# A two-layer graph convolution: the next graph's rows loaded into z early in a step and normalised in place

## Chip, cores and metric

One core of one Trainium2 chip runs the whole program. The metric is the device time of one execution in microseconds; of the kernel before, three executions were timed and their median counts.

## What is computed

The input `x` is 16 graphs of 512 nodes with 384 features in float32, `adj` holds 16 matrices of 512x512. The program runs an attention layer and then two graph-convolution layers, each part on a normalised copy of its input and added back to it. The change touches the convolution alone:

```python
def layer(h, params):
    wl, b_l, ws, b_s, wr, b_r, g, beta = params
    u = jnp.einsum('bid,bjd->bij', h, h) / temper
    a = jax.nn.softmax(u, axis=-1)
    delta = a * adjacency_matrix
    attn = delta / (jnp.sum(delta, axis=-1, keepdims=True) + 1e-10)
    hl, hs, hr = h @ wl.T + b_l, h @ ws.T + b_s, h @ wr.T + b_r
    ctx = (attn * upper) @ hl + diag_a[..., None] * hs + (attn * lower) @ hr
    o = (ctx - mean) / jnp.sqrt(var + LN_EPS) * g + beta
    return (jax.nn.relu(o), None)

x = x + attention(jnp.maximum(_layernorm(x, axis=-1), 0.0), ...)
h = jnp.maximum(_layernorm(x, axis=-1), 0.0)
x = x + two_layers(h, ...)
```

(The lines of the reference are shortened here.) The rows of x after the attention are called x1. They are used twice in the convolution: normalised, as the input of the first layer, and as they are, for the residual sum at the end.

## The kernel before

The attention phase writes x1 to memory. The convolution phase works on the 16 graphs in pairs. A pair has four **steps**: step 0 is the even graph's first layer, step 1 the odd graph's first, steps 2 and 3 the second layer of each. `walk` (L775) unrolls the first pair, loops over six pairs and unrolls the last. Every engine has its own instruction stream, written out by hand in the order of the calls; semaphores tie them together. e counts the steps from 0 to 31.

A step goes like this. A matrix that float32 matmuls need is held as a high and a low part, so that each product is three matmuls.

- PE (TensorE) computes the similarities (L977 to L982), then twelve **products**, number k = 0 to 11 (`projections`, L985): for each of four row blocks r the LEFT, RIGHT and SELF weights, nine 128x384 matmuls each (L990). Two PSUM banks take turns: product k waits until the bias of product k-2 has been added (L987). After products 4, 6, 8 and 10 it transposes a block of the weighted adjacency (`transpose_delta`, L1007). Then come four **mixes** (`mix`, L1023; mix 0 waits at L1014 for the low parts of the rows of seven products), and behind mix 0 the transposes of the next step's input z (`features`, L963, two thirds after mix 0, the last third after mix 1).
- DVE (VectorE) negates and weighs the similarities, then for every k adds the bias (`add_bias`, L1211), in k = 1, 2, 3, 5 takes a diagonal (L1197), in k = 1 to 4 does what is left of the step before (scale, residual L1262), and in k = 4, 6, 8, 10 splits off the low part of the transposed block (`split_weights`, L1216). After the products it finishes the mixes (L1229), with their statistics (L1236 to L1245) and scaling (L1256), and splits the features (L1164, L1168).
- ACT (ScalarE) copies the high part of each row product (L1094) as soon as its bias is added, and the high part of each transposed block (L1101), in the order of k.
- POOL (GpSimd) subtracts to get the low part of each of the eight LEFT/RIGHT row products (`split_rows` 0 to 7, L902, of products k = 0, 1, 3, 4, 6, 7, 9, 10), masks the diagonal blocks (`mask_diagonal` 0 to 3, L880, two instructions each) and computes powers: L858 for x1's rows, L887 for the mix.
- SP issues all DMAs in program order.

Steps 0 and 3 also prepare a new graph, since the step that follows them starts a first layer on x1: step 0 prepares the odd graph of the pair, step 3 the even graph of the next pair. These are **preparing steps**, 15 in all. In them DVE takes the statistics of the four row blocks of x1 (`stats_of_x`, L1142: two after product 7's bias, one each after 8 and 9), their moments (L1150) in k = 9, POOL makes the reciprocal deviation (`rstd_of_x`, L856 and L858) after `split_rows` 6, and DVE writes the four normalised blocks to `z` (`scale_x`, L1158) behind all of k = 11. `x1[q]` is one buffer per graph of the pair; it is read by the statistics, the scaling and, two steps of the same graph later, the residual (L1262). It is reloaded in four parts of 192 KB (L799) right behind the stores of the graph before.

## Time and profile before

| | |
|---|---|
| median of 3 executions | 2583.1 us |
| lowest, highest | 2570.97, 2586.84 us |
| span of the profiled execution | 2572.7 us |
| instructions | 59823 |
| PE busy | 2396.1 us, 93% of the span |
| DVE busy | 1871.4 us, 73% |
| ACT busy | 1422.0 us, 55% |
| POOL busy | 1049.5 us, 41% |

The span runs from the first to the last instruction of the one execution that was profiled; the page gives no other time for that execution. The shares are averages over both phases. The convolution fills about the second half of the span: its first input is scaled at 1266 us. A wait row says which engine stood idle, at which line, and who released it.

### The profile page before, as it was taken

The numbers are of one execution on the slowest core, as the hardware profiler recorded it, in microseconds if no ns is written. First come the engines' busy times: TensorE is split into PE (matmuls) and PEld (weight loads), VectorE is DVE, ScalarE is ACT, GpSimd is POOL, SyncE is SP. The second block draws the span as 40 slices with busy tenths as digits, with TensorE's granted clock in tenths as the row PEclk, the third lists the DMA queues.
The fourth block names the chain that finished last, engine by engine and source line by source line (L and its number), as shares of the span: only waits on it lengthen the run. The fifth ranks groups of instructions, "written<-read, shape, count | busy, mean of one in ns | idle before, by whom it ended". The sixth has DMA issues, their size and how long they took to land.

```text
span 2572.7 us, 59823 instructions
## 1 busy us (share of the span) xinstructions
PE 2396.1 (93%) x19446; PEld 2160.0 (84%) x19446; DVE 1871.4 (73%) x4503; ACT 1422.0 (55%) x3174; POOL 1049.5 (41%) x1085
## 2 busy tenths in 40 slices
PE   6788998999998999999799999999999999999998
PEld 5677786777777777778699999998999989999997
DVE  4877676777767677677677867778677776777866
ACT  4677786888877788888633233332333323334232
POOL 2222022222212222211155646556465564655646
PEclk9999999999999999999899999999999999999999
DMA  5354443554543565454401101011010110100100
GB/s 147 74 126 122 117 115 84 141 134 115 141 121 74 121 141 127 122 139 127 120 17 40 44 17 42 26 43 41 17 42 25 41 43 17 42 25 32 52 1 25
DMA packets 115246, 195.75 MB, mean 76 GB/s; under 512 B 18160, under 2 KB 55536, under 8 KB 114928
## 3 DMA queue, kind: packets, MB, share of 16 engines
q1 hardware_dynamic: 114928, 191.70, 28.8%
q8 instruction: 177, 2.90, 0.5%
q14 instruction: 141, 1.16, 0.1%
HBM read 65.80 MB, written 25.17 MB: 35 GB/s over the span
## 4 chain that ended last, share of the span: by engine, by line
PE 32%; POOL 7%; issue 6%; DVE 4%; ACT 1%; POOLq 0%; DVEq 0%; ACTq 0%
PE b_ps_rows L990 15%; PE b_ps_mixed L1023 10%; PE b_ps_u L977 4%; DVE b_z L1158 2%; PE b_ps_t L963 2%; POOL b_rows L902 2%; PE b_ps_t L1007 1%; POOL z_or_y L894 1%; POOL z_or_y L896 1%; POOL b_at_diag L880 1%; POOL b_rstd_m L887 1%; DVE adj_or_delta L1189 1%; POOL b_rstd_x L858 0%; PE b_ps_u L982 0%; ACT b_h_hi L1070 0%
## 5 line engine op out<-in xcount | busy, mean ns | idle before, releaser
L500 ACT ACTIVATE a_probs<-a_probs,a_neg_max 128x512 f32<-128x512 f32 x768 | 551.3, 719 | 144.0 <-DVE a_neg_max L616 142.5
L374 PE MATMUL a_ps_probs_t<-a_ident,a_probs 128*128 128x128 f32 x3072 | 467.9, 275 | 9.0 <-ACT a_probs_t L493 8.2
L374 PEld LDWEIGHTS a_ps_probs_t<-a_ident,a_probs 128*128 128x128 f32 x3072 | 383.7, 142 | 92.3 <-ACT a_probs_t L493 14.4
L990 PE MATMUL b_ps_rows<-b_w_hi,b_h_lo 128*128 128x384 f32 x1152 | 404.1, 351 | 8.8 <-DVE b_full L1211 7.6
L493 ACT ACTIVATE a_probs_t<-a_ps_probs_t 128x512 f32<-128x512 f32 x576 | 341.1, 592 | 112.4 <-PE a_ps_probs_t L374 103.2
L363 PE MATMUL a_ps_scores<-a_stack 128*128 128x512 f32 x768 | 342.9, 447 | 54.4 <-DVE a_neg_max L616 23.1
L990 PE MATMUL b_ps_rows<-b_w_hi,b_h_hi 128*128 128x384 f32 x1152 | 388.0, 337 | 0.0
L990 PE MATMUL b_ps_rows<-b_w_lo,b_h_hi 128*128 128x384 f32 x1152 | 387.9, 337 | 0.0
L902 POOL TENSOR_TENSOR b_rows<-b_full,b_rows 128x384 fp32r<-128x384 f32 x256 | 266.8, 1042 | 278.9 <-ACT b_rows L1094 277.5
L616 DVE CUSTOM_DVE_ANT_0 a_probs<-a_ps_scores,a_neg_adj_odd 128x512 f32<-128x512 f32 x384 | 262.3, 687 | 140.8 <-PE a_ps_scores L363 137.0
L616 DVE CUSTOM_DVE_ANT_0 a_probs<-a_ps_scores,neg_adj_or_x 128x512 f32<-128x512 f32 x384 | 262.7, 686 | 126.1 <-PE a_ps_scores L363 123.8
L1094 ACT ACTIVATE b_rows<-b_full 128x384 fp32r<-128x384 f32 x256 | 134.2, 524 | 325.3 <-DVE b_full L1211 325.3
L990 PEld LDWEIGHTS b_ps_rows<-b_w_hi,b_h_lo 128*128 128x128 f32 x1152 | 217.0, 188 | 15.5 <-DVE b_full L1211 12.4
L363 PEld LDWEIGHTS a_ps_scores<-a_stack 128*128 128x128 f32 x768 | 146.9, 191 | 97.6 <-issue 41.8
L1023 PE MATMUL b_ps_mixed<-b_rows,b_at 128*128 128x384 f32 x1152 | 228.3, 342 | 0.2 <-DVE b_w_lo L1135 0.2
L990 PEld LDWEIGHTS b_ps_rows<-b_w_lo,b_h_hi 128*128 128x128 f32 x1152 | 217.5, 189 | 0.0
L990 PEld LDWEIGHTS b_ps_rows<-b_w_hi,b_h_hi 128*128 128x128 f32 x1152 | 216.8, 188 | 0.0
L390 PE MATMUL a_ps_ctx<-a_probs_t,a_v 128*32 128x128 f32 x6144 | 209.9, 278 | 3.4 <-ACT a_probs_t L493 1.1
L1023 PEld LDWEIGHTS b_ps_mixed<-b_rows,b_at 128*128 128x128 f32 x1152 | 200.7, 189 | 0.5 <-DVE b_w_lo L1135 0.5
L887 POOL TENSOR_TENSOR b_rstd_m<-b_var_m,b_minus_half 128x1 f32<-128x1 f32 x128 | 93.2, 728 | 255.0 <-DVE b_var_m L1245 253.5
L880 POOL TENSOR_TENSOR b_at_diag<-b_at,b_masks 128x256 fp32r<-128x256 f32 x256 | 189.9, 763 | 6.8 <-DVE b_at L1216 5.8
L390 PEld LDWEIGHTS a_ps_ctx<-a_probs_t,a_v 128*32 128x32 f32 x6144 | 158.0, 110 | 39.5 <-issue 26.0
(143 smaller groups left out, 4842.1 us busy)
## 6 DMA issues: line engine op xcount, KB each, us to landing
a_stack<-a_qk_src SPq DMA_DIRECT2D x768, 128.0 KB, 2.6
adj_or_delta<-in_adj_dram SPq DMA_DIRECT2D x16, 1024.0 KB, 9.6
x_dram<-a_x SPq DMA_DIRECT2D x64, 192.0 KB, 2.0
out_dram<-z_or_y SPq DMA_DIRECT2D x64, 192.0 KB, 2.2
b_adj_even<-in_adj_dram SPq DMA_DIRECT2D x8, 1024.0 KB, 5.1
b_adj_odd<-in_adj_dram SPq DMA_DIRECT2D x8, 1024.0 KB, 7.1
x_or_own<-in_x_dram SPq DMA_DIRECT2D x8, 768.0 KB, 4.6
a_x_odd<-in_x_dram SPq DMA_DIRECT2D x8, 768.0 KB, 4.6
```

What stands on the lines that cost most here:

```text
L363: nc.tensor.matmul(ps_scores[n % 2][:, :], stack[:, h, 0, cols(r)], stack[:, h, 1, :], start=True, stop=True).then_inc(scores_mm, 1)
L374: last = nc.tensor.transpose(ps_probs_t[u % 2][:, cols(k)], probs[:, u % 4, cols(k)], ident[:, :])
L390: last = nc.tensor.matmul(ps_ctx[cols(j, HD), cols(r)], v_sb[:, vp, k, t * P + j * HD:t * P + (j + 1) * HD], probs_t[:, (HG * g + j) % 8, ...
L493: act.activation(probs_t[:, u % 8, :, :], ps_probs_t[u % 2][:, :].rearrange("p (k q) -> p k q", k=R), ACT.Copy).then_inc(pt_by_act, 1)
L500: act.activation(probs[:, n % 4, :], probs[:, n % 4, :], ACT.Exp, scale=-1.0, bias=neg_max[:, n:n + 1], accum_out=row_sum[:, par, r, h:h + ...
L616: nc.vector.tensor_tensor_reduce(out=probs[:, n % 4, :], in0=ps_scores[n % 2][:, :], in1=neg_adj[par][:, r], scale=1.0, scalar=3.0e38, op0 ...
L880: last = pool.tensor_tensor(at_diag[:, r, side, :, :], at[:, r, :, r, :].bitcast(F32), masks[:, side, :].unsqueeze(1).to_broadcast([P, 2, ...
L887: pool.tensor_tensor(rstd_m[:, r:r + 1], var_m[:, r:r + 1], minus_half[:, 0:1], ALU.pow).then_inc(rstd_ready, 1)
L902: pool.tensor_tensor(rows[:, m, 1, r, :], full[:, k % 4, :], rows[:, m, 0, r, :].bitcast(F32), ALU.subtract).then_inc(rows_lo, 1)
L990: last = nc.tensor.matmul(ps_rows[k % 2][:, 0:D], h_part[a][:, c, cols(r)], w_part[b][:, l, m, c, :], start=(c == 0 and n == 0), stop=(c = ...
L1023: last = nc.tensor.matmul(ps_mixed[r % 2][:, 0:D], weights[:, a, :], rows[:, side, b, k, :], start=(j == 0 and n == 0), stop=(j == len(blo ...
L1094: act.activation(rows[:, m, 0, r, :], full[:, k % 4, :], ACT.Copy).then_inc(rows_hi, 1)
```

## The change

A new semaphore `z_loaded` and a new DMA (`load_z`) bring all four row blocks of the next graph (768 KB) straight into `z`, as soon as PE has transposed what z held before. The statistics read z instead of x1, and the scaling reads and writes z. The statistics move from k = 7, 8, 9 to k = 5 and 6, two each; the moments from k = 9 to k = 7; the four scalings from behind k = 11 to k = 9 (one), 10 (two) and 11 (one). On POOL `rstd_of_x` moves ahead of `split_rows` 6. The wait for the x1 buffer moves to the first residual. For the very first graph the old form is kept under new names.

```diff
--- before.py
+++ after.py
@@ -745,6 +745,7 @@
         const_made = sem("b_const_made")
         wt_mm, wt_hi, wt_lo = sem("b_wt_mm"), sem("b_wt_hi"), sem("b_wt_lo")
         x1_loaded = [hand_over.x1_loaded, sem("b_x1_loaded1")]
+        z_loaded = sem("b_z_loaded")
         adj_loaded = [sem(f"b_adj_loaded{q}") for q in range(2)]
         stats_x, aggr_x = sem("b_stats_x"), sem("b_aggr_x")
         eps_x, rstd_x_ready = sem("b_eps_x"), sem("b_rstd_x_ready")
@@ -801,12 +802,19 @@
             def load_adj(b, q):
                 sp.dma_start(adj_sb[q][:, :, :], adj_v[b]).then_inc(adj_loaded[q], 16)
 
+            def load_z(b, e):
+
+                sp.wait_ge(ht_mm, e * C + C)
+                sp.sem_inc(settled_sp, 1)
+                sp.dma_start(z[:, :, :], x1_v[b]).then_inc(z_loaded, 16)
+
             def pair(i, leading, following):
                 for q in range(2):
                     if following:
                         sp.wait_ge(delta_ready, i * STEPS * R + (2 + q) * R + R)
                         sp.sem_inc(settled_sp, 1)
                         load_adj(i * 2 + 2 + q, q)
+                        load_z(i * 2 + 2 + q, i * STEPS + 3 + q)
                     for r in range(R):
                         sp.wait_ge(y_done, i * 2 * R + q * R + r + 1)
                         sp.sem_inc(settled_sp, 1)
@@ -827,6 +835,7 @@
                 if m == 1:
                     sp.wait_ge(wt_mm, C)
                 sp.dma_start(raw[3 + m], w[L - 1].rearrange("(c p) n -> p c n", p=P)).then_inc(weights_in[1 + m], 16)
+            load_z(1, 0)
             for r in range(R):
                 load_x1(1, 1, r)
             sp.wait_ge(wt_mm, len(CHUNKS))
@@ -914,9 +923,9 @@
                     split_rows(e, 4)
                     split_rows(e, 5)
                     mask_diagonal(e, 1)
-                    split_rows(e, 6)
                     if s == 0 or (s == STEPS - 1 and following):
                         rstd_of_x(i * 2 + (1 if s == 0 else 2))
+                    split_rows(e, 6)
                     mask_diagonal(e, 2)
                     split_rows(e, 7)
                     mask_diagonal(e, 3)
@@ -1138,8 +1147,8 @@
             def stats_of_x(i, q, r):
 
                 if r == 0:
-                    dve.wait_ge(x1_loaded[q], (i * R + R) * 16)
-                nc.vector.bn_stats(bn_x[:, r, :], x1[q][:, r]).then_inc(stats_x, 1)
+                    dve.wait_ge(z_loaded, (i * 2 + q) * 16)
+                nc.vector.bn_stats(bn_x[:, r, :], z[:, r]).then_inc(stats_x, 1)
 
             def moments_of_x(i, q):
                 k, e = i * 2 + q, i * STEPS + q
@@ -1154,8 +1163,18 @@
                 k, e = i * 2 + q, i * STEPS + q
                 if r == 0:
                     dve.wait_ge(rstd_x_ready, k + 1)
-                    dve.wait_ge(ht_mm, e * C)
-                nc.vector.tensor_scalar(z[:, r], x1[q][:, r], mv_x[:, r, 0:1], rstd_x[:, r:r + 1],
+                nc.vector.tensor_scalar(z[:, r], z[:, r], mv_x[:, r, 0:1], rstd_x[:, r:r + 1],
+                                        ALU.subtract, ALU.mult).then_inc(z_ready, 1)
+
+            def stats_of_first(r):
+                if r == 0:
+                    dve.wait_ge(x1_loaded[0], R * 16)
+                nc.vector.bn_stats(bn_x[:, r, :], x1[0][:, r]).then_inc(stats_x, 1)
+
+            def scale_first(r):
+                if r == 0:
+                    dve.wait_ge(rstd_x_ready, 1)
+                nc.vector.tensor_scalar(z[:, r], x1[0][:, r], mv_x[:, r, 0:1], rstd_x[:, r:r + 1],
                                         ALU.subtract, ALU.mult).then_inc(z_ready, 1)
 
             def split_features(e, s, c):
@@ -1258,6 +1277,8 @@
 
             def add_residual(i, q, r):
 
+                if r == 0:
+                    dve.wait_ge(x1_loaded[q], (i * R + R) * 16)
                 dve.wait_ge(y_shifted, i * 2 * R + q * R + r + 1)
                 nc.vector.scalar_tensor_tensor(out=y[:, r], in0=y[:, r], scalar=0.0, in1=x1[q][:, r],
                                                op0=ALU.max, op1=ALU.add).then_inc(y_done, 1)
@@ -1305,15 +1326,14 @@
                         if k in AT_AFTER:
                             split_weights(e, AT_AFTER[k])
                         if nxt:
-                            for r in {7: (0, 1), 8: (2,), 9: (3,)}.get(k, ()):
+                            for r in {5: (0, 1), 6: (2, 3)}.get(k, ()):
                                 stats_of_x(*nxt, r)
-                        if nxt and k == 9:
-                            moments_of_x(*nxt)
+                            if k == 7:
+                                moments_of_x(*nxt)
+                            for r in {9: (0,), 10: (1, 2), 11: (3,)}.get(k, ()):
+                                scale_x(*nxt, r)
                         if s == 0 and not leading and k in CHUNK_AFTER:
                             chunk_lo(CHUNK_AFTER[k])
-                    if nxt:
-                        for r in range(R):
-                            scale_x(*nxt, r)
                     following_step = s < STEPS - 1 or following
                     moments_of_mixed(i, e, s, 0)
                     if following_step:
@@ -1329,12 +1349,12 @@
                     scale_mixed(i, e, s, 2)
 
             for r in range(R):
-                stats_of_x(0, 0, r)
+                stats_of_first(r)
             moments_of_x(0, 0)
             for n in range(SECOND):
                 if n == 2:
                     for r in range(R):
-                        scale_x(0, 0, r)
+                        scale_first(r)
                 chunk_lo(n)
             for c in range(C):
                 split_features(0, 0, c)
```

The three pieces below are from one preparing step 3 (that of a pair behind which one more follows). On DVE, around products 5 to 7, before. L1211 is the addition of a bias (`x_or_own` in k = 5, `b_full` with `b_ps_rows0` in k = 6, with `b_ps_rows1` in k = 7), L1197 the diagonal, L1216 `split_weights`, L1142 the statistics:

```order
L1211 TENSOR_TENSOR x_or_own<-b_ps_rows1,b_bias 128x384
L1197 ISA b_diag_out,b_diag<-adj_or_delta,b_ident 128x128
L1197 ISA b_diag 128x1
L1203 REGISTER_ALU
L1209 REGISTER_ALU
L1211 TENSOR_TENSOR b_full<-b_ps_rows0,b_bias 128x384
L1216 TENSOR_TENSOR b_at<-b_ps_t1,b_at 128x512
L1203 REGISTER_ALU
L1209 REGISTER_ALU
L1211 TENSOR_TENSOR b_full<-b_ps_rows1,b_bias 128x384
L1141 ISA
L1142 BN_STATS b_bn_x<-neg_adj_or_x1 128x6 x2
```

and after, where L1230, L1216, L1235 and L1151 are the same four in that order:

```order
L1216 ISA b_diag_out,b_diag<-adj_or_delta,b_ident 128x128
L1216 ISA b_diag 128x1
L1150 ISA
L1151 BN_STATS b_bn_x<-b_z 128x6 x2
L1222 REGISTER_ALU
L1228 REGISTER_ALU
L1230 TENSOR_TENSOR b_full<-b_ps_rows0,b_bias 128x384
L1235 TENSOR_TENSOR b_at<-b_ps_t1,b_at 128x512
L1151 BN_STATS b_bn_x<-b_z 128x6 x2
L1222 REGISTER_ALU
L1228 REGISTER_ALU
L1230 TENSOR_TENSOR b_full<-b_ps_rows1,b_bias 128x384
```

Two statistics now stand ahead of the bias of product 6 and two more behind `split_weights` and ahead of the bias of product 7; before, all stood behind the bias of product 7.

On DVE at the end of the products, before. L1211 with `b_ps_rows0` is the bias of product 10, with `x_or_own` that of product 11, L1158 the scaling of x1, L1229 the first finish of a mix:

```order
L1209 REGISTER_ALU
L1211 TENSOR_TENSOR b_full<-b_ps_rows0,b_bias 128x384
L1216 TENSOR_TENSOR b_at<-b_ps_t1,b_at 128x512
L1203 REGISTER_ALU
L1211 TENSOR_TENSOR x_or_own<-b_ps_rows1,b_bias 128x384
L1156 REGISTER_ALU
L1157 REGISTER_ALU
L1158 TENSOR_SCALAR b_z<-neg_adj_or_x1,b_mv_x,b_rstd_x 128x384 x4
L1229 SCALAR_TENSOR_TENSOR b_mixed<-x_or_own,b_diag,b_ps_mixed0 128x384
```

and after, where the first row of L1230 is the bias of product 9 and L1166 the scaling:

```order
L1230 TENSOR_TENSOR b_full<-b_ps_rows1,b_bias 128x384
L1165 REGISTER_ALU
L1166 TENSOR_SCALAR b_z<-b_z,b_mv_x,b_rstd_x 128x384
L1222 REGISTER_ALU
L1228 REGISTER_ALU
L1230 TENSOR_TENSOR b_full<-b_ps_rows0,b_bias 128x384
L1235 TENSOR_TENSOR b_at<-b_ps_t1,b_at 128x512
L1166 TENSOR_SCALAR b_z<-b_z,b_mv_x,b_rstd_x 128x384 x2
L1222 REGISTER_ALU
L1230 TENSOR_TENSOR x_or_own<-b_ps_rows1,b_bias 128x384
L1166 TENSOR_SCALAR b_z<-b_z,b_mv_x,b_rstd_x 128x384
L1248 SCALAR_TENSOR_TENSOR b_mixed<-x_or_own,b_diag,b_ps_mixed0 128x384
```

The first scaling stands ahead of the bias of product 10, two stand behind `split_weights` 3, and one behind the bias of product 11.

On POOL before. L902 is `split_rows` 6, L856 and L858 are `rstd_of_x`, L880 is `mask_diagonal` 2:

```order
L901 REGISTER_ALU
L902 TENSOR_TENSOR b_rows<-b_full,b_rows 128x384
L854 ISA
L856 TENSOR_SCALAR b_var_x<-b_mv_x 128x4
L857 REGISTER_ALU
L858 TENSOR_TENSOR b_rstd_x<-b_var_x,b_minus_half 128x4
L877 REGISTER_ALU
L880 TENSOR_TENSOR b_at_diag<-b_at,b_masks 128x256 x2
```

and after, where the first L889 is `mask_diagonal` 1, L865 and L867 are `rstd_of_x`, and L911 is `split_rows` 6:

```order
L889 TENSOR_TENSOR b_at_diag<-b_at,b_masks 128x256 x2
L863 ISA
L865 TENSOR_SCALAR b_var_x<-b_mv_x 128x4
L866 REGISTER_ALU
L867 TENSOR_TENSOR b_rstd_x<-b_var_x,b_minus_half 128x4
L910 REGISTER_ALU
L911 TENSOR_TENSOR b_rows<-b_full,b_rows 128x384
L886 REGISTER_ALU
L889 TENSOR_TENSOR b_at_diag<-b_at,b_masks 128x256 x2
```

`rstd_of_x` is moved from behind `split_rows` 6 to in front of it.

## Rows read from the trace of the kernel before

**Rows 1.** The page: span, busy time of each engine, chain by line.

```profile
span 2572.7 us, 59823 instructions
...
PE 2396.1 (93%) x19446; PEld 2160.0 (84%) x19446; DVE 1871.4 (73%) x4503; ACT 1422.0 (55%) x3174; POOL 1049.5 (41%) x1085
...
PE b_ps_rows L990 15%; PE b_ps_mixed L1023 10%; PE b_ps_u L977 4%; DVE b_z L1158 2%; PE b_ps_t L963 2%; POOL b_rows L902 2%; PE b_ps_t L1007 1%; POOL z_or_y L894 1%; POOL z_or_y L896 1%; POOL b_at_diag L880 1%; POOL b_rstd_m L887 1%; DVE adj_or_delta L1189 1%; POOL b_rstd_x L858 0%; PE b_ps_u L982 0%; ACT b_h_hi L1070 0%
```

**Rows 2.** Waits of PE in the convolution: us in total, times, longest.

```profile
PE b_ps_t L963 <- DVE b_z L1158: 21.9, 15, 1.9
PE b_ps_rows L990 <- DVE b_full L1211: 7.6, 15, 0.8
```

**Rows 3.** Timeline of PE in a step 3: start, us, engine, line, names, count, idle before.

```profile
1899.44 0.60 PE L1007 MATMUL b_ps_t<-b_ident,adj_or_delta 128*128 128x128 f32 x4
1899.79 0.42 PE L990 MATMUL b_ps_rows<-b_w_hi,b_h_lo 128*128 128x384 f32 x1
...
1905.03 1.72 PE L1023 MATMUL b_ps_mixed<-b_rows,b_at 128*128 128x384 f32 x9
...
1909.26 1.07 PE L963 MATMUL b_ps_t<-b_ident,b_z 128*128 128x128 f32 x8 [1.47 <-DVE b_z L1158]
```

**Rows 4.** Timeline of DVE in the same step.

```profile
1895.78 0.08 DVE L1197 DVE_READ_ACCUMULATOR2_ANT b_diag<- 128x1 f32 x1
1896.15 0.56 DVE L1211 TENSOR_TENSOR b_full<-b_ps_rows,b_bias 128x384 f32<-128x384 f32 x1 [0.29 <-PE b_ps_rows L990]
1897.79 0.69 DVE L1216 TENSOR_TENSOR b_at<-b_ps_t,b_at 128x512 fp32r<-128x512 f32 x1 [1.08 <-ACT b_at L1101]
1898.40 0.55 DVE L1211 TENSOR_TENSOR b_full<-b_ps_rows,b_bias 128x384 f32<-128x384 f32 x1
1898.96 1.02 DVE L1142 BATCH_NORM_STATS2 b_bn_x<-neg_adj_or_x 128x6 f32<-128x384 f32 x2
1899.90 0.54 DVE L1211 TENSOR_TENSOR x_or_own<-b_ps_rows,b_bias 128x384 f32<-128x384 f32 x1
...
1905.22 0.56 DVE L1211 TENSOR_TENSOR x_or_own<-b_ps_rows,b_bias 128x384 f32<-128x384 f32 x1 [0.25 <-PE b_ps_rows L990]
1905.70 3.32 DVE L1158 TENSOR_SCALAR b_z<-neg_adj_or_x,b_mv_x,b_rstd_x 128x384 f32<-128x384 f32 x4
```

**Rows 5.** Timeline of ACT in the same step.

```profile
1896.74 0.52 ACT L1094 ACTIVATE b_rows<-b_full 128x384 fp32r<-128x384 f32 x1 [2.65 <-DVE b_full L1211]
1897.18 0.58 ACT L1101 ACTIVATE b_at<-b_ps_t 128x512 fp32r<-128x512 f32 x1
1898.98 0.53 ACT L1094 ACTIVATE b_rows<-b_full 128x384 fp32r<-128x384 f32 x1 [1.22 <-DVE b_full L1211]
```

**Rows 6.** Timeline of POOL in the same step.

```profile
1899.58 1.01 POOL L902 TENSOR_TENSOR b_rows<-b_full,b_rows 128x384 fp32r<-128x384 f32 x1 [1.22 <-ACT b_rows L1094]
1900.55 1.44 POOL L880 TENSOR_TENSOR b_at_diag<-b_at,b_masks 128x256 fp32r<-128x256 f32 x2
...
1904.05 0.23 POOL L856 TENSOR_SCALAR b_var_x<-b_mv_x 128x4 f32<-128x4 f32 x1
1904.36 1.04 POOL L858 TENSOR_TENSOR b_rstd_x<-b_var_x,b_minus_half 128x4 f32<-128x4 f32 x1
```

**Rows 7.** Scaling of x1: one line's durations (min/median/max), and the first four.

```profile
L1158 DVE TENSOR_SCALAR b_z<-neg_adj_or_x,b_mv_x,b_rstd_x x32: 473/874/1164, 1266.0 to 2393.6; 128x384 f32<-128x384 f32 x32
...
1266.01 1.64 DVE L1158 TENSOR_SCALAR b_z<-neg_adj_or_x,b_mv_x,b_rstd_x 128x384 f32<-128x384 f32 x4
```

**Rows 8.** Timeline of PE at the end of the first pair's step 0.

```profile
1305.30 1.83 PE L1023 MATMUL b_ps_mixed<-b_rows,b_at 128*128 128x384 f32 x9 [0.20 <-DVE b_w_lo L1135]
...
1309.15 1.09 PE L963 MATMUL b_ps_t<-b_ident,b_z 128*128 128x128 f32 x8 [0.98 <-DVE b_z L1158]
```

**Rows 9.** A load of 768 KB (last column: us to landing), and the transposes that free z.

```profile
x_or_own<-in_x_dram SPq DMA_DIRECT2D x8, 768.0 KB, 4.6
...
1871.74 0.60 PE L963 MATMUL b_ps_t<-b_ident,b_z 128*128 128x128 f32 x4
```

## Prediction

> **What bounds the kernel now.** I read the page first. PE is busy for 93% of the span of 2572.7 us, and the chain by line is mostly products and mixes, with one foreign entry, DVE's scaling of x1 at L1158 with 2% [rows 1]. So PE's work sets the time, and only what makes PE stand idle in the convolution can be won or lost. The view of PE's waits says where: 21.9 us at the transposes of z, 15 times, released by L1158, and 7.6 us at the products, 15 times, released by a bias [rows 2]. The 15 are the 15 preparing steps. Third, the timelines of one such step, to be held side by side. On PE the reader sees mix 0 start at 1905.03 and the transposes only at 1909.26, after 1.47 us of idleness, so that without a wait they would have started at 1907.79 [rows 3]. On DVE four scalings run from 1905.70 for 3.32 us, to 1909.02, and PE's transposes follow 0.24 us later [rows 4]. The first pair's step waits 0.98 us [rows 8]; the other 14 share 20.9 us, 1.49 each.
>
> The change wants to have z ready earlier. What it can give is therefore at most these 21.9 us. What it can cost depends on what DVE and POOL do between products 5 and 11, since every bias that comes late holds PE (product k waits for the bias of k-2) or ACT and then POOL. I work this out for the step of the rows, instruction by instruction, and take it for all 14.
>
> **The statistics, moved ahead of the biases of products 6 and 7.** DVE is free at 1895.86 (the end of the diagonal) and idles 0.29 us before the bias of product 6 at 1896.15 [rows 4]. Two statistics cost 0.94 us (1898.96 to 1899.90, rows 4), so they end at 1896.80 and this bias starts 0.65 us late. ACT starts its row copy 0.03 us after that bias and the copy of the transposed block 0.44 us after that (1896.74, 1897.18) [rows 5], and both are tied to the bias by ACT's order. `split_weights` 1 followed at 1897.79 at once, after 1.08 us of waiting for ACT [rows 4]: it moves to 1898.44. The idle time of DVE before it is not used, because the second pair of statistics stands behind it. It takes 0.61 us to the next start, then 0.94 us of statistics, and the bias of product 7 starts at 1899.99 instead of 1898.40, 1.59 us late, and ends at 1900.54.
>
> **Product 9, a new wait.** It needs the bias of product 7. Before, this ended at 1898.95 and product 9 started at 1899.79 [rows 3, 4], 0.84 us of slack. Now PE starts it at about 1900.60: 0.81 us of new wait, and everything behind it on PE moves by that. Mix 0 could start at 1905.84.
>
> **POOL, and when rstd comes.** ACT copies 0.03 us after the bias for 0.53 us, and `split_rows` 5 follows 0.07 us later [rows 5, 6]: it starts at 1901.17 instead of 1899.58, the whole 1.59 us late. The two mask instructions start 0.97 us after it and take 1.44 us, to 1903.58; then 0.09 us, and from the start of L856 to the end of L858 it is 1.35 us (1904.05 to 1905.40) [rows 6]. So rstd is ready at 1905.01. Before, it was ready at 1905.40. Moving `rstd_of_x` ahead of `split_rows` 6 has saved some 2 us, and the late bias of product 7 has eaten 1.6 of them: what is left is 0.39 us. `split_rows` 6 now runs after it, to about 1906.05, and mix 0 waits for it: start 1906.1, transposes possible at 1908.9 (mix 0 and its gap are 1907.79 - 1905.03 = 2.76 us).
>
> **The scalings, moved between the last biases.** The first stands in k = 9, so DVE, which works in order, waits there for rstd. Queued behind it are the bias of product 10, `split_weights` 3, two scalings, the bias of product 11 and the last scaling. Before, the first two and the last bias were done before the scalings began, in the time in which POOL made rstd. Start of the first scaling: 0.30 us after rstd, as before (1905.40 to 1905.70), so 1905.31. Then four scalings at the 3.32 us of [rows 4], a bias at 0.48 us twice (1905.22 to 1905.70, rows 4) and `split_weights` at 0.61: 1905.31 + 3.32 + 0.96 + 0.61 = 1910.20. PE needs bias 10 and 11 for nothing soon, so these two cost nothing themselves, but they lie in front of z. Against 1909.02 z is ready 1.18 us later, and later than the 1908.9 that PE allows, so z decides again. **Per preparing step +1.18 us**: about 0.8 us of idleness at product 9, a little at mix 0, and 1.5 at the transposes, in place of 1.47. Behind the transposes everything hangs on them as before.
>
> The price of a scaling is the softest term. With POOL idle the first four took 1.64 us [rows 7]; beside POOL's work they take 3.32, and single ones up to 1.16 us [rows 7]. In the new places POOL is busy without a gap (`split_rows` 6, mask 2, `split_rows` 7, mask 3 one behind another), so I take 3.32 and keep 1.64 and 4 x 1.16 = 4.64 as bounds. That source and destination are one tile now has no row; these bounds hold for it too, nearest the middle one.
>
> **First pair, step 0.** Mix 0 also waits for the last low part of a weight, which DVE makes in k = 10, now behind three scalings (3 x 0.83 = 2.5 us). It already waited for it, 0.20 us [rows 8]. Mix 0 starts 2.5 us later or more, while the 0.98 us wait at the transposes goes. I take +2 us, with 0 and +4 as bounds.
>
> **What costs nothing.** The new 768 KB load: z is free at 1872.34, when the last transposes end (1871.74 + 0.60); a load of that size lands in 4.6 us [rows 9], at 1877, and the statistics want it at 1895.86. Cover 18 us; were it gone, each us would count. Queued behind SP's new wait are the stores and x1 loads of the graph before, whose y comes later in the same step, so nobody waits for them; the weigh of the next adjacency is a step away. Removed waits on x1 and on the transposes were passed already. The moments in k = 7 fall into DVE's slack before the next `split_weights`. If all this cover failed by a few tenths of a us per step, that would be some us in all.
>
> **Sum.** 14 x 1.18 + 2 = 18.5 us more. The profiled execution would have a span of 2591.2 us. It is shorter by 10.4 us than the median of the runs shown (2583.1), and of what lies around the span no row tells; I add the sum to the median: 2601.6 us, 0.7% slower.
>
> **Rivals.**
>
> A, the wait goes away. If the bias of product 7 were not late and z were ready before 1907.79 everywhere, the 21.9 us of [rows 2] would vanish: 2561.2 us. For it speaks that the wait is real, and that DVE has idle gaps of 0.29 and 1.08 us; against it that the second gap lies in front of `split_weights`, not behind it, and that 3.3 us of scalings must fit between rstd and the transposes. Chance 0.10.
>
> B, the scalings are cheap, interleaved as they are. At 1.64 us for four, z is ready at 1908.5 and PE decides, at 1908.9, 0.37 us earlier than 1909.26. 14 x 0.37 = 5.2 us gained, 2 lost in the first pair: 2579.9 us. For it: 0.47 us is on record for one. Against it: POOL is busy beside all four. Chance 0.14.
>
> The Trainium skill has a price for them. Its page "VectorE: DVE Perf Modes", section "The TRN2 errata — SBUF-src ops pay a fixed extra latency per instruction", gives 58 cycles plus elements over the mode's factor at 0.96 GHz, and its section "The perf-mode tier table (the rule you actually need)" a factor of 2 for this operation in float32. An estimate from that page is (58 + 192)/0.96 = 260 ns, 1.04 us for four, and the sum would be rival B's, since PE then decides. The rows here speak against it, with 1.64 us for four alone and 3.32 beside POOL; "GPSIMD Engine Reference", section "Key points", says that GpSimd shares its SBUF interfaces with VectorE, and the doubling agrees with that.
>
> C, clearly slower. Each scaling, now reading and writing z while POOL reads and writes beside it, takes the 1.16 us that single ones show [rows 7]: 14 x (4.64 - 3.32) = 18.5 us on top, 2620.1 us. It decides from a mean of about 0.96 us a scaling, where 14 steps lose 25.8 us together with the first pair. Against it: the median is 0.87. Chance 0.10.
>
> **Chances and range.** My forecast has 0.66, A 0.10, B 0.14, C 0.10. A measurement of this kernel can tell about 1%, 25.8 us, from no change. My case is beyond that if the step's loss is above 1.7 us instead of 1.18, which I hold for one in seven or eight of its cases; with C that is 0.19 for slower by over 1%. A falls short of 1% and is over it only with luck in the runs: 0.02. Within 1%: 0.79. The range leaves out A and the upper part of C: 2570 to 2617 us.
>
> **What would show it.** In the profile of the changed kernel: PE waits at L990 for a bias some 14 times more, about 0.8 us each, always at product 9; the first scaling starts right after L867 and about 0.4 us earlier relative to the products' start than before; PE's wait at the transposes has not gone but is around 1.3 to 1.5 us; from the start of a preparing step's products to the transposes it takes 1.2 us more than before. Wrong would be: no wait at product 9, or statistics that do not hold the bias; a wait at the transposes near zero (A or B); four scalings well under or over 3.3 us in sum (B or C); any wait of DVE for the load of z.

## The result

The changed kernel takes 1.0056 times as long as the one before, 95% interval 1.0029 to 1.0082, from 20 executions of each: 2586.42 us (median) against 2569.99 us. It is slower by 0.6%, some 14 us, which is within the 1% that the prediction took as the least that a measurement of this kernel can tell from no change; the interval is narrower than that and leaves out no change. The kernel before gave a lower median here than in the three executions shown ahead of the prediction (2583.1 us), so times are compared as ratios and, where single waits are spoken of, as stretches of the profiled executions. The ratios leave out the few executions of a kernel that were over 1.5% longer than its fastest.

Part of the noise lies ahead of the convolution. The attention phase, which no edit touches, ends at a different time in each profiled execution: the first transposes of z begin at 1247.8 us in the earliest of the twelve traces of this document and at 1276.9 us in the latest. So I also compare **the convolution stretch**, from these transposes to the end of the span: 1302.5 us before, 1314.3 us in the changed kernel, 11.8 us longer.

The page of the changed kernel, against [rows 1]. The span is 12.3 us longer; DVE's scaling, now L1166, stands at 1% of the chain instead of 2%, rstd (L867) at 1% instead of 0%, and the bias (L1230) has come into it:

```profile
span 2585.0 us, 59877 instructions
...
PE 2401.6 (93%) x19446; PEld 2157.1 (83%) x19446; DVE 1866.2 (72%) x4503; ACT 1420.7 (55%) x3174; POOL 1047.9 (41%) x1085
...
PE b_ps_rows L999 11%; PE b_ps_mixed L1032 9%; PE b_ps_u L986 4%; POOL b_rows L911 1%; PE b_ps_t L972 1%; POOL b_at_diag L889 1%; POOL z_or_y L903 1%; POOL z_or_y L905 1%; DVE b_z L1166 1%; PE b_ps_t L1016 1%; DVE b_full L1230 1%; POOL b_rstd_x L867 1%; DVE adj_or_delta L1208 1%; DVE b_at L1235 0%; POOL b_rstd_m L896 0%
```

PE's waits in the convolution of the changed kernel, against [rows 2] (us in total, times, longest):

```profile
PE b_ps_t L972 <- DVE b_z L1166: 13.2, 14, 1.0
PE b_ps_rows L999 <- DVE b_full L1230: 12.0, 28, 0.7
PE b_ps_u L986 <- issue: 8.7, 5, 1.9
PE b_ps_mixed L1032 <- DVE b_w_lo L1144: 2.9, 1, 2.9
```

The wait at the transposes fell from 21.9 to 13.2 us. The waits at the products went from 15 to 28, the first pair's mix 0 waits 2.9 us, and a line that the prediction had not looked at grew to 8.7 us. Before, it was:

```profile
PE b_ps_u L977 <- issue: 3.2, 5, 1.0
```

These are five waits of the kind "issue", in which PE waits for nothing that the profile shows, at the first similarity of a step 0. They stand where PE jumps back to the head of the loop.

The timeline of PE in a preparing step 3 of the changed kernel, against [rows 3]:

```profile
1906.20 0.60 PE L1016 MATMUL b_ps_t<-b_ident,adj_or_delta 128*128 128x128 f32 x4
1907.24 0.44 PE L999 MATMUL b_ps_rows<-b_w_hi,b_h_lo 128*128 128x384 f32 x1 [0.44 <-DVE b_full L1230]
...
1912.69 1.83 PE L1032 MATMUL b_ps_mixed<-b_rows,b_at 128*128 128x384 f32 x9
...
1916.55 1.06 PE L972 MATMUL b_ps_t<-b_ident,b_z 128*128 128x128 f32 x8 [0.98 <-DVE b_z L1166]
```

Product 9 waits for a bias, as predicted. Mix 0 starts at 1912.69, right after `split_rows` 6 has ended on POOL (1911.62 + 1.01, in the fence of POOL below), as predicted too, and the transposes still wait. On DVE in the same step, against [rows 4]:

```profile
1902.57 0.08 DVE L1216 DVE_READ_ACCUMULATOR2_ANT b_diag<- 128x1 f32 x1
1902.57 1.01 DVE L1151 BATCH_NORM_STATS2 b_bn_x<-b_z 128x6 f32<-128x384 f32 x2
1903.49 0.54 DVE L1230 TENSOR_TENSOR b_full<-b_ps_rows,b_bias 128x384 f32<-128x384 f32 x1
1905.11 0.69 DVE L1235 TENSOR_TENSOR b_at<-b_ps_t,b_at 128x512 fp32r<-128x512 f32 x1 [1.08 <-ACT b_at L1110]
1905.71 1.01 DVE L1151 BATCH_NORM_STATS2 b_bn_x<-b_z 128x6 f32<-128x384 f32 x2
1906.64 0.54 DVE L1230 TENSOR_TENSOR b_full<-b_ps_rows,b_bias 128x384 f32<-128x384 f32 x1
...
1911.69 1.16 DVE L1166 TENSOR_SCALAR b_z<-b_z,b_mv_x,b_rstd_x 128x384 f32<-128x384 f32 x1 [1.94 <-POOL b_rstd_x L867]
1912.78 0.55 DVE L1230 TENSOR_TENSOR b_full<-b_ps_rows,b_bias 128x384 f32<-128x384 f32 x1
1913.24 0.67 DVE L1235 TENSOR_TENSOR b_at<-b_ps_t,b_at 128x512 fp32r<-128x512 f32 x1
1913.84 1.62 DVE L1166 TENSOR_SCALAR b_z<-b_z,b_mv_x,b_rstd_x 128x384 f32<-128x384 f32 x2
1915.38 0.54 DVE L1230 TENSOR_TENSOR x_or_own<-b_ps_rows,b_bias 128x384 f32<-128x384 f32 x1
1915.85 0.47 DVE L1166 TENSOR_SCALAR b_z<-b_z,b_mv_x,b_rstd_x 128x384 f32<-128x384 f32 x1
```

The reader is to count from the end of the last diagonal (1902.65 here, 1895.86 before). DVE waits 1.94 us for rstd with the bias of product 10 behind it. z is ready at 13.67 us (before 13.16) and the transposes start at 13.90 (before 13.40). On POOL, against [rows 6], the late row copy pushes everything up to rstd:

```profile
1907.82 1.02 POOL L911 TENSOR_TENSOR b_rows<-b_full,b_rows 128x384 fp32r<-128x384 f32 x1 [2.14 <-ACT b_rows L1103]
1908.79 1.43 POOL L889 TENSOR_TENSOR b_at_diag<-b_at,b_masks 128x256 fp32r<-128x256 f32 x2
1910.31 0.23 POOL L865 TENSOR_SCALAR b_var_x<-b_mv_x 128x4 f32<-128x4 f32 x1
1910.62 1.04 POOL L867 TENSOR_TENSOR b_rstd_x<-b_var_x,b_minus_half 128x4 f32<-128x4 f32 x1
1911.62 1.01 POOL L911 TENSOR_TENSOR b_rows<-b_full,b_rows 128x384 fp32r<-128x384 f32 x1
```

A clean measure of one preparing step is the distance on PE from the start of the transposes of z in a step 0 to their start in the step 3 of the same pair. It holds three steps, one of them preparing, and no turn of the loop. I call it **the step distance**. Before it is 118.40 us (1468.79 to 1587.19), in the changed kernel 118.89 (1471.76 to 1590.65), and the other pairs of the loop repeat both within 0.1 us, save one of before (119.21). So a preparing step lost 0.49 us. (The first pair, ahead of the loop, took 118.21 and 118.83.)

Where the 12.3 us of span went, in round numbers: 1.9 us in the first pair's step (mix 0 starts at 1308.35 instead of 1305.30 [rows 8], the wait of 0.98 us behind it is gone, and the transposes start at 1311.08 instead of 1309.15), 14 x 0.49 = 6.9 us in the others, 5.5 us in the issue waits. That is 14.3, and some 2 us come back elsewhere: 0.8 us are the one long step of before, and 1.4 us come back behind the turns, where PE waits less for a bias at the products that follow. From the transposes of a step 3 over the turn to those of the next step 0 it takes 42.6 us before, 43.4 to 43.7 us in the run load_only and 43.8 to 44.1 us in the changed kernel, which also holds the 0.49 us of a preparing step. (In each, one turn that was longer by a fall of the clock is left aside.) Net of what comes back, the longer issue wait thus costs 0.8 us a turn, 4 us in all.

### The profile page after: what moved, and what is told of

Its sections match the earlier page's. It is cut to its first block and busy times, and to the rows that moved or that the text cites. A ratio compares the mean times of both kernels' runs of the same rounds, so it can differ in the third digit from the quotient of the medians.

```text
span 2585.0 us, 59877 instructions
## 1 busy us (share of the span) xinstructions
PE 2401.6 (93%) x19446; PEld 2157.1 (83%) x19446; DVE 1866.2 (72%) x4503; ACT 1420.7 (55%) x3174; POOL 1047.9 (41%) x1085
## 3 DMA queue, kind: packets, MB, share of 16 engines
q14 instruction: 141, 1.16, 0.1%
## 5 line engine op out<-in xcount | busy, mean ns | idle before, releaser
L911 POOL TENSOR_TENSOR b_rows<-b_full,b_rows 128x384 fp32r<-128x384 f32 x256 | 266.8, 1042 | 290.6 <-ACT b_rows L1103 289.1
L889 POOL TENSOR_TENSOR b_at_diag<-b_at,b_masks 128x256 fp32r<-128x256 f32 x256 | 190.4, 765 | 6.9 <-DVE b_at L1235 6.0
```

What stands on the lines that cost most here:

```text
L889: last = pool.tensor_tensor(at_diag[:, r, side, :, :], at[:, r, :, r, :].bitcast(F32), masks[:, side, :].unsqueeze(1).to_broadcast([P, 2, ...
L911: pool.tensor_tensor(rows[:, m, 1, r, :], full[:, k % 4, :], rows[:, m, 0, r, :].bitcast(F32), ALU.subtract).then_inc(rows_lo, 1)
```

## The experiments

Three causes were to be told apart: the place of the statistics, the place of the scalings, and the new load. The first four runs put one or all of the orders back, or hold the load back. Starts within a step are counted from the end of the last diagonal, as above.

**load_only** keeps the load and the in-place form and puts all orders back:

```diff
-                            for r in {5: (0, 1), 6: (2, 3)}.get(k, ()):
+                            for r in {7: (0, 1), 8: (2,), 9: (3,)}.get(k, ()):
                                 stats_of_x(*nxt, r)
-                            if k == 7:
+                            if k == 9:
                                 moments_of_x(*nxt)
-                            for r in {9: (0,), 10: (1, 2), 11: (3,)}.get(k, ()):
-                                scale_x(*nxt, r)
...
+                    if nxt:
+                        for r in range(R):
+                            scale_x(*nxt, r)
...
+                    split_rows(e, 6)
                     if s == 0 or (s == STEPS - 1 and following):
                         rstd_of_x(i * 2 + (1 if s == 0 else 2))
-                    split_rows(e, 6)
```

> Only the load into z and the in-place form are kept; statistics, moments, rstd and scalings stand where they stood before. My theory (the new places of the statistics, in front of the biases of products 6 and 7, and of the scalings cost the time in the step) expects PE's wait at the transposes of z back at 1.5 us in each preparing step, no new wait at product 9, and steps as long as before. A second theory for another part of the loss, that the 768 KB load into z, issued just ahead of the turn of the loop, lengthens PE's wait of the kind called issue at the first similarity of a loop turn (0.5 to 1.0 us before, 1.6 to 1.9 us in the changed kernel, 5 times), expects these waits to be 1.6 us or more here too: about 5.5 us more than before in all, a span near 2578 us. The rival that the in-place form itself is slow expects four scalings to take more than 3.3 us and the transposes to come later than before.

Measured: ratio to before 1.0023 (0.9989 to 1.0056), which alone does not tell it from the kernel before, span 2576.0 us. PE's waits in the convolution:

```profile
PE b_ps_t L972 <- DVE b_z L1166: 21.4, 15, 1.5
PE b_ps_u L986 <- issue: 8.9, 5, 1.9
PE b_ps_rows L999 <- DVE b_full L1230: 5.2, 12, 0.7
```

The steps are those of before (step distance 118.37 us, no wait at product 9), and four scalings in place take as long as they took from x1:

```profile
1909.01 3.33 DVE L1166 TENSOR_SCALAR b_z<-b_z,b_mv_x,b_rstd_x 128x384 f32<-128x384 f32 x4
```

So the in-place form costs nothing, and the load alone makes the issue waits long.

**late_load** is the changed kernel with the odd graph's load behind the step's similarities:

```diff
                         load_adj(i * 2 + 2 + q, q)
+                        if q == 1:
+                            sp.wait_ge(u_mm, i * STEPS * R + STEPS * R + R)
+                            sp.sem_inc(settled_sp, 1)
                         load_z(i * 2 + 2 + q, i * STEPS + 3 + q)
```

> The changed kernel, with the odd graph's load into z held back until that step's similarities are done, which is behind the turn of the loop. If the load ahead of the turn makes PE's issue wait longer, the 5 waits fall from 1.6 to 1.9 us back to 0.5 to 1.0 us, and the time is about 5.5 us (0.2%) shorter than that of the changed kernel; all else in the step stays: 0.42 us of wait at product 9 and 0.95 us at the transposes. If the longer issue wait comes from something else, from longer code on some engine or from the order on DVE, it stays at 1.6 us or more.

Measured: ratio 1.0000 (0.9964 to 1.0036). The span of 2575.4 us is 9.6 us shorter than that of the changed kernel, but 4.1 us of this lie in the attention phase; the convolution stretch is 5.5 us shorter. PE's waits:

```profile
PE b_ps_t L975 <- DVE b_z L1169: 13.1, 14, 1.0
PE b_ps_rows L1002 <- DVE b_full L1233: 12.5, 28, 0.7
PE b_ps_u L989 <- issue: 3.8, 5, 1.0
```

The issue waits are back at 3.8 us, everything else stays (step distance 118.90). The load ahead of the turn of the loop is the cause of the longer issue waits. Of the 5.5 us of stretch, some 4 are this; the rest is mostly one fall of the clock behind a turn of the changed kernel (last section). The two views of the DMA traffic show what meets there. In the changed kernel, from 1920 to 1928 us:

```profile
DMA packets 529, 0.80 MB, mean 100 GB/s; under 512 B 16, under 2 KB 528, under 8 KB 528
...
q1 hardware_dynamic: 528, 0.79, 31.0%
q8 instruction: 1, 0.02, 0.8%
```

and in late_load around the same turn, from 1913.5 to 1921.5 us:

```profile
DMA packets 1, 0.02 MB, mean 2 GB/s; under 512 B 0, under 2 KB 0, under 8 KB 0
...
q8 instruction: 1, 0.02, 1.0%
```

The view counts a packet of instructions into the traffic of the core's 16 DMA engines; it is alone in one case, and with 528 packets of z in the other. Views of narrow windows date it. In late_load the packet starts 2.1 to 2.2 us before PE runs out of matmuls, at all five turns, in the changed kernel only 1.0 to 1.2 us before. From its start to PE's next matmul it is 2.8 to 2.9 us in the changed kernel, no more than the 2.7 to 3.2 us of late_load, and its own time is no longer either (1.0 us against 0.9 to 1.4). So the whole delay of 1.1 us lies ahead of the packet's start, and the last of z's packets start 0.2 to 0.3 us behind it. That it waits until the data has drained is the likely link. The runs show that moving the load moves the wait; what holds the packet they do not show. The Trainium skill's page "Runtime: NRT & Kernel Launch", section "Instruction fetch mechanics", says that a taken branch whose target is not at hand forces a DMA fetch of the code before execution goes on. The trace agrees, with such a packet and an issue wait at each of the five turns, the wait 0.6 to 1.0 us long in late_load.

**stats_back** is the changed kernel with statistics and moments at their old places:

```diff
-                            for r in {5: (0, 1), 6: (2, 3)}.get(k, ()):
+                            for r in {7: (0, 1), 8: (2,), 9: (3,)}.get(k, ()):
                                 stats_of_x(*nxt, r)
-                            if k == 7:
+                            if k == 9:
                                 moments_of_x(*nxt)
```

> The changed kernel, with statistics and moments of x1 back in products 7, 8 and 9, the rest as changed. My theory expects the waits at product 9 to go, and the first scaling to start, counted from the end of the last diagonal, at 8.8 us (rstd begins behind the moments, which end where they ended before) instead of 9.0 us in the changed kernel, with the transposes at 13.4 to 13.6 us, as in the kernel before (13.40 us) and some 0.4 us earlier than in the changed one (13.90 us): 5 to 6 us less than the changed kernel, so about 0.3% slower than before. The rival that the statistics cost nothing where they are and that the scalings alone do the harm expects no difference from the changed kernel in the transposes.

Measured: ratio 1.0069 (1.0030 to 1.0108). The waits at product 9 are gone, the first scaling starts at 8.84 us and the transposes at 13.67 us. The step distance is 118.66: 0.23 us better than the changed kernel, where I expected 0.3 to 0.5. For rstd the old places are nearly as late as the new ones (8.80 us against 9.01), by another way: POOL now waits 1.32 us for the moments, and mix 0 waits 0.50 us for `split_rows` 6, which stands behind rstd:

```profile
1920.20 0.23 POOL L865 TENSOR_SCALAR b_var_x<-b_mv_x 128x4 f32<-128x4 f32 x1 [1.32 <-DVE b_mv_x L1159]
```

The transposes come just behind the 13.4 to 13.6 us that I expected; I had left out this wait at mix 0. The times of the two kernels are not told apart.

**scale_back** is the changed kernel with the scalings behind product 11:

```diff
-                            for r in {9: (0,), 10: (1, 2), 11: (3,)}.get(k, ()):
-                                scale_x(*nxt, r)
...
+                    if nxt:
+                        for r in range(R):
+                            scale_x(*nxt, r)
```

> The changed kernel, with the four scalings behind all of product 11 again, the statistics early. My theory expects the wait of 0.42 us at product 9 to stay. The bias of product 11 then ends about 0.7 us later than before, four scalings take 3.3 us, and the transposes start 14.0 to 14.2 us behind the end of the last diagonal (13.40 before, 13.90 in the changed kernel): equal to or 0.2 us a step slower than the changed kernel, 0 to 4 us in all. The rival that the interleaving is what loses the time expects the transposes at or before 13.4 us.

Measured: ratio 1.0120 (1.0036 to 1.0205, a wide interval from only 4 executions), step distance 118.93 us, transposes at 13.93 us, just ahead of the 14.0 to 14.2 us that I expected, and the wait of 0.42 us at product 9 as in the changed kernel. Interleaved or not, z is ready within 0.02 us of the same time, so with rstd this late the scalings' place is worth nothing either way. What makes the whole kernel slower than the changed one by its ratio, if it is, does not lie in the steps.

**placed** is built from this: late load (as in the run late_load, not repeated in the cut), rstd ahead of `split_rows` 6, and every moved instruction in a gap of DVE.

```diff
+                        if nxt:
+                            for r in {6: (0, 1), 7: (2, 3)}.get(k, ()):
+                                stats_of_x(*nxt, r)
+                            if k == 8:
+                                moments_of_x(*nxt)
+                            if k == 10:
+                                scale_x(*nxt, 0)
                         if k in AT_AFTER:
                             split_weights(e, AT_AFTER[k])
-                        if nxt:
-                            for r in {5: (0, 1), 6: (2, 3)}.get(k, ()):
-                                stats_of_x(*nxt, r)
-                            if k == 7:
-                                moments_of_x(*nxt)
-                            for r in {9: (0,), 10: (1, 2), 11: (3,)}.get(k, ()):
-                                scale_x(*nxt, r)
                         if s == 0 and not leading and k in CHUNK_AFTER:
                             chunk_lo(CHUNK_AFTER[k])
+                        if nxt and k == 10:
+                            for r in (1, 2, 3):
+                                scale_x(*nxt, r)
```

> The load into z is kept (the odd one held back as in the run late_load), and each moved instruction is put into a gap of DVE: two statistics between the bias of product 6 and split_weights 1, two behind the bias of product 7, the moments behind the bias of product 8, the first scaling between the bias of product 10 and split_weights 3, the other three behind split_weights 3 and ahead of the bias of product 11; rstd stays ahead of split_rows 6. My theory, worked from the step before: rstd is ready about 2.0 us earlier than in the kernel before, z is ready at about the time at which mix 0 ends, and PE's wait at the transposes falls from 1.47 us to 0.2 us or less with no new wait at the products. From the transposes of a step 0 to those of the step 3 of the same pair it takes 117.0 to 117.3 us, against 118.40 before and 118.89 in the changed kernel. About 18 to 20 us less than before in all, 0.7 to 0.8%. The rival that z's readiness is bound by POOL beside DVE, wherever the scalings stand, expects a wait of 0.9 us or more.

Measured: ratio to before 0.9920 (0.9885 to 0.9955), faster by 0.8%. The convolution stretch is 16.6 us shorter than before. The step distance is 117.40 us, 1.0 us shorter than before and 0.1 us above the range that I expected. PE's waits in the convolution:

```profile
PE b_ps_rows L1002 <- DVE b_full L1233: 6.8, 14, 0.8
PE b_ps_t L975 <- DVE b_z L1169: 6.3, 14, 0.5
PE b_ps_u L989 <- issue: 3.8, 5, 0.9
```

On DVE in a step 3:

```profile
1888.71 0.56 DVE L1233 TENSOR_TENSOR b_full<-b_ps_rows,b_bias 128x384 f32<-128x384 f32 x1 [0.29 <-PE b_ps_rows L1002]
1889.18 1.01 DVE L1154 BATCH_NORM_STATS2 b_bn_x<-b_z 128x6 f32<-128x384 f32 x2
1890.34 0.69 DVE L1238 TENSOR_TENSOR b_at<-b_ps_t,b_at 128x512 fp32r<-128x512 f32 x1
...
1896.33 0.85 DVE L1169 TENSOR_SCALAR b_z<-b_z,b_mv_x,b_rstd_x 128x384 f32<-128x384 f32 x1
...
1897.70 2.88 DVE L1169 TENSOR_SCALAR b_z<-b_z,b_mv_x,b_rstd_x 128x384 f32<-128x384 f32 x3
```

The 1.08 us that DVE waited for ACT ahead of `split_weights` 1 [rows 4] is now filled with the first two statistics, and that instruction is not later. The wait at the transposes is 0.47 us where I expected 0.2 at most: three scalings beside POOL took 2.88 us and not the 2.5 (3 x 0.83) that I had counted.

**placed_early_load** has the odd load where the change puts it:

```diff
-                        if q == 1:
-                            sp.wait_ge(u_mm, i * STEPS * R + STEPS * R + R)
-                            sp.sem_inc(settled_sp, 1)
                         load_z(i * 2 + 2 + q, i * STEPS + 3 + q)
```

> As the run placed, but with the odd load into z where the change puts it, just ahead of the turn of the loop. If that load is what lengthens the issue wait, the 5 waits are 1.6 us or more again, against 0.5 to 1.0 us in placed, and the time is 5 us longer; the steps themselves are as in placed.

Measured: ratio 0.9943 (0.9902 to 0.9984), issue waits 9.3 us in all, step distance 117.38. The waits are as expected, so the load's effect is seen on a second kernel. The ratios differ in the expected sense, and their intervals do not tell them apart. The profiled spans even go the other way (2546.6 us here, 2555.1 us in placed), but only by the attention phase: the convolution stretch is 1292.9 us against 1286.0, 6.9 us longer.

**placed_rstd_old** has rstd behind `split_rows` 6:

```diff
+                    split_rows(e, 6)
                     if s == 0 or (s == STEPS - 1 and following):
                         rstd_of_x(i * 2 + (1 if s == 0 else 2))
-                    split_rows(e, 6)
```

> As the run placed, but with rstd of x behind split_rows 6 on POOL, as before the change. My theory expects rstd about 1.5 to 2.0 us later, DVE waiting for it at the first scaling in product 10 and holding split_weights 3 behind it, so that PE waits 1.5 us or more at the transposes: no gain over the kernel before, perhaps 0.3 us a step worse. If the order on POOL does not matter, it equals placed.

Measured: ratio 1.0080 (1.0045 to 1.0116), step distance 119.05 (0.65 us worse than before, where I expected 0.3), and a wait at the transposes of 2.1 us, 29.2 us in all. rstd comes at 9.51 us instead of the 7.55 of placed. The order on POOL is what makes the early statistics pay.

**placed_x1** is the kernel before with the DVE loop and the POOL order of placed, so that x1 is read from its buffers and nothing is loaded into z:

```diff
                 if r == 0:
-                    dve.wait_ge(z_loaded, (i * 2 + q) * 16)
-                nc.vector.bn_stats(bn_x[:, r, :], z[:, r]).then_inc(stats_x, 1)
+                    dve.wait_ge(x1_loaded[q], (i * R + R) * 16)
+                nc.vector.bn_stats(bn_x[:, r, :], x1[q][:, r]).then_inc(stats_x, 1)
...
-                nc.vector.tensor_scalar(z[:, r], z[:, r], mv_x[:, r, 0:1], rstd_x[:, r:r + 1],
+                nc.vector.tensor_scalar(z[:, r], x1[q][:, r], mv_x[:, r, 0:1], rstd_x[:, r:r + 1],
```

> As the run placed, but with no load into z: statistics and scalings read the x1 buffers, as before the change, which also removes the load ahead of the turn of the loop. If z's early load is what makes early statistics possible, DVE waits for the four x1 parts in product 6 in steps that follow a residual (the last part is issued about 1.8 us before the statistics and lands 2.7 us later, so 1 us of wait or more), which delays the biases of products 7 and 8 and makes PE wait 0.5 us or more somewhere in the step. If the order alone is what matters, it equals placed within 3 us.

Measured: ratio 1.0043 (1.0002 to 1.0083). The step distance varies from 118.3 to 120.8 us, PE waits 21.0 us at the products, up to 2.3 us at once. DVE in a step 3 shows why, behind the bias of product 6:

```profile
1894.80 1.02 DVE L1142 BATCH_NORM_STATS2 b_bn_x<-neg_adj_or_x 128x6 f32<-128x384 f32 x2 [3.53 <-DMA neg_adj_or_x<-x_dram]
```

The x1 rows, loaded where they are, arrive too late for statistics in product 6. This is what the load into z is good for, and the idea of the change is sound in this.

**placed_stats_early** is placed with statistics and moments where the change has them.

```diff
-                            for r in {6: (0, 1), 7: (2, 3)}.get(k, ()):
-                                stats_of_x(*nxt, r)
-                            if k == 8:
-                                moments_of_x(*nxt)
...
+                        if nxt:
+                            for r in {5: (0, 1), 6: (2, 3)}.get(k, ()):
+                                stats_of_x(*nxt, r)
+                            if k == 7:
+                                moments_of_x(*nxt)
```

> The run placed, with statistics and moments where the change puts them (products 5, 6 and 7), the scalings and rstd as in placed. My theory: the bias of product 7 is 1.45 us late again, PE waits 0.4 us at product 9, and rstd, which hangs on that bias through ACT and split_rows 5, comes 1.4 us later than in placed. From the transposes of a step 0 to those of the step 3 of the pair it takes 118.3 to 118.6 us instead of 117.40: the gain over the kernel before (118.40) is gone by this placing alone. The rival that only the scalings' places decide expects 117.4.

Measured: ratio 1.0026 (0.9991 to 1.0061), step distance 118.84, the wait at product 9 back. This one part costs 1.44 us a step (I expected 0.9 to 1.2), more than placed had won, and leaves the distance of the changed kernel.

**placed_scales_spread** is placed with the scalings in products 9, 10 and 11:

```diff
-                            if k == 10:
-                                scale_x(*nxt, 0)
...
-                        if nxt and k == 10:
-                            for r in (1, 2, 3):
-                                scale_x(*nxt, r)
+                        if nxt:
+                            for r in {9: (0,), 10: (1, 2), 11: (3,)}.get(k, ()):
+                                scale_x(*nxt, r)
```

> The run placed, with the scalings where the change puts them (one in product 9, two in 10, one in 11), statistics, moments and rstd as in placed. DVE waits for rstd at the first scaling with the bias of product 10 behind it, but rstd now comes early. My theory: the spread places cost little in themselves, the same gap of 117.3 to 117.6 us as in placed (117.40), and only the first pair's step loses some 2 us, since the last weight's low part stands behind three scalings. The rival that the spread scalings are the fault of the change expects 118.0 us or more.

Measured: ratio 0.9955 (0.9913 to 0.9996), step distance 117.40, as placed. The spreading is harmless once rstd is early. The expected 2 us in the first pair's step did not come (0.3 us of wait for the weight's low part), probably since in this version the low parts stand ahead of the scalings of the same product.

This run is also late_load with nothing but the order of DVE's statistics and moments changed (they now stand ahead of `split_weights` in their product, and the weights' low parts ahead of the scalings). The same step costs 118.90 us there and 117.40 here. So of all that the change moves, the place of the statistics is what loses the time in a step.

All runs side by side. The convolution stretch is given as its difference from before, in the one profiled execution of each run; the falls of the clock behind a turn are told in the last section.

| run | ratio to before | step distance, us | issue waits, us | convolution stretch, us | falls of the clock behind a turn |
|---|---|---|---|---|---|
| before | 1 | 118.40 | 3.2 | 0 | 0 |
| changed kernel | 1.0056 | 118.89 | 8.7 | +11.8 | 1 |
| load_only | 1.0023 | 118.37 | 8.9 | +3.7 | 1 |
| late_load | 1.0000 | 118.90 | 3.8 | +6.3 | 0 |
| stats_back | 1.0069 | 118.66 | 9.6 | +14.2 | 2 |
| scale_back | 1.0120 | 118.93 | 9.2 | +16.5 | 4 |
| placed | 0.9920 | 117.40 | 3.8 | -16.6 | 0 |
| placed_early_load | 0.9943 | 117.38 | 9.3 | -9.6 | 1 |
| placed_rstd_old | 1.0080 | 119.05 | 3.8 | +19.9 | 0 |
| placed_x1 | 1.0043 | 118.3 to 120.8 | 4.2 | +12.2 | 0 |
| placed_stats_early | 1.0026 | 118.84 | 3.0 | +5.7 | 0 |
| placed_scales_spread | 0.9955 | 117.40 | 3.5 | -17.4 | 0 |

## Why the prediction was right in direction, and which of its steps failed

**Direction and mechanism: right.** The forecast was 0.7% slower (18.5 us), measured is 0.6% (0.3 to 0.8). The statistics ahead of the biases of products 6 and 7 hold the bias of product 7 (at 3.99 us from the diagonal; worked out 4.13), PE waits at product 9, the delay runs through ACT and `split_rows` 5 to rstd (ready at 9.01 us; worked out 9.15), and DVE waits for it in product 9. That this place is what costs is shown twice, by placed_stats_early (it brings the loss to placed) and by placed_scales_spread (late_load with the statistics placed elsewhere has a step distance of 117.40 us, 1.0 us less than before). Rival A, the wait simply goes, and rival C, the in-place form is slow, have fallen; the latter by load_only. The absolute time, 2601.6 us, was too high mainly because it stood on a median of three (2583.1), which became 2570.0 with twenty.

**The wait at product 9: half of what was worked out.** The row shows 0.44 us, where 0.81 was expected. Product 9 starts 4.59 us from the diagonal instead of 3.93, so it is 0.66 us late; 0.14 us is the bias that comes earlier than worked out. The rest is how the rows are to be read: before, product 9 started at 1899.79, 0.25 us ahead of the end (1900.04) that the row gives for the transposes in front of it, and idleness is counted only from that end.

**The term of +1.18 us a step failed by its size: 0.49 measured.** Three of its parts were off. The chain to rstd was shorter by 0.14 us, most of it because an instruction of DVE starts 0.08 us before the one ahead of it ends (1902.57 and 1902.65). From rstd to the first scaling I took the 0.30 us of before; it was 0.03 us (1911.66 to 1911.69). Before, the bias of product 11 was in front and ended only at 1905.78 by the row, so those 0.30 us were no latency, and I should have seen it. And the scalings with what lies between them took 4.63 us instead of 4.89. The rows of the scalings alone add up to 3.25 us (1.16, 1.62 and 0.47), close to the 3.32 that was taken and far from the 1.64 of rival B: this rival has fallen in the changed kernel, and with it the price of the page of the Trainium skill named there. Single scalings took 0.47 to 1.16 us side by side with POOL.

**The first pair's step: right,** 1.9 us for the 2 taken, by the wait named (2.9 us at mix 0).

**"What costs nothing: the new load": wrong, a cost of 5.5 us was put at nothing.** I looked at when the load lands and at who queues behind SP's wait, and not at what else uses the DMA engines at that moment. It is issued just before PE turns its loop, and lengthens the issue wait by 1.1 us at each of five turns, 5.5 us, shown by load_only, late_load and placed_early_load; 4 us are left of it after what comes back behind the turn. To this comes 1.6 us at a turn behind which the clock falls.

**The sum was saved by luck.** The two steps that failed have opposite signs: 14 x 0.69 = 9.7 us too much in the steps, 4 to 5.5 us too little at the turns. So the 18.5 us came out nearer the 12.3 us of span than the terms were to what they stand for: the steps gave 6.9 us where 16.5 had been taken.

**"PE needs bias 10 and 11 for nothing soon": right.** Placed puts the bias of product 11 behind all four scalings, and PE gains no new wait. The range of 2570 to 2617 us held the median.

The change therefore has a good idea in it (z loaded early, rstd ahead of `split_rows` 6) and spoils it by where it puts four statistics. In the version placed both are used and the kernel before is beaten by 0.8%.

## What to carry to other kernels

Before moving work earlier on an engine that works in order, look for its idle gap and at what released that gap: statistics put in front of the instruction that waits fill it for nothing, put in front of the one that feeds the waiting chain they lengthen the wait itself. When a result is needed sooner, follow the whole chain to it through the other engines; 0.94 us twice on DVE came out as 1.45 us on POOL (`split_rows` 5 at 5.17 us from the diagonal instead of 3.72). And a transfer that is early enough for its reader can still be in the way of another, so look at what crosses it in time, a loop's turn among them. Where a part of the program that no edit touches varies by more than the effect, compare the stretch that holds the edit.

## What the hardware showed unexpectedly

A 768 KB load in flight at the turn of PE's loop lengthened the issue wait from the range of 0.5 to 1.0 us to that of 1.6 to 2.1 us, in all five kernels with it (sums of 8.7 to 9.6 us over five turns), against 3.0 to 4.2 us in the seven without, the kernel before among them.

The longer wait can cost more than itself. In the changed kernel, at the third turn, PE's row and the stretch behind it (length, then PE busy, and the granted clock ahead of the last two columns):

```profile
1927.77 0.57 PE L986 MATMUL b_ps_u<-b_h_hi,b_h_lo 128*128 128x512 f32 x1 [1.85 <-issue]
```

```profile
1928.00:1931.40 3.40, 3.40 (x9) 2.65 (x9) 0.33 (x1) 0.00 (x0) 3.30 (x4) 0.51 0.03 10
```

The granted clock was 0.51 there, the lower level of 1.2 GHz, and from transposes to transposes this turn took 45.55 us, some 1.6 us more than the other four (43.80 to 44.14). In the five traces with the load ahead of the turn the clock fell so behind 9 of 25 issue waits (4 of 5 in scale_back), in the seven without it behind none of 35.

In placed_rstd_old the longer idleness of PE cost more than itself. The timeline of its transposes, in a step 3, and then the stretches:

```profile
1579.40 1.90 PE L975 MATMUL b_ps_t<-b_ident,b_z 128*128 128x128 f32 x8 [2.12 <-DVE b_z L1169]
```

```profile
1577.20:1579.40 2.20, 0.08 (x2) 0.03 (x1) 2.20 (x4) 0.00 (x0) 1.74 (x3) 1.00 0.00 0
1579.40:1581.50 2.10, 2.10 (x10) 2.10 (x11) 1.66 (x5) 0.76 (x2) 0.00 (x0) 0.51 0.00 0
...
1624.20:1626.40 2.20, 2.20 (x16) 2.20 (x17) 1.73 (x6) 1.09 (x2) 0.00 (x0) 1.00 0.00 0
```

PE had stood idle for 2.12 us. Then the granted clock was 0.51, the lower level again, for the next 2.1 us, and eight transposes took 1.90 us instead of 1.06. It was so in all six steps 3 of the loop, while the step 0 that follows this one, with 2.14 us of idleness, kept 1.00. What makes the difference between them no run here shows.
